# Split MLP activations in two copies by pair parity, made batch by batch in mid-pair

### Which function is being tuned?

```python
def _L0_cond_ref(x, c, ...):          # x: 32 x 128 x 576, float32
    ...
    x = x + gate_msa[:, None, :] * o                       # attention half of the block
    h2 = modulate(rmsnorm(x, g2, D), scale_mlp, shift_mlp) # h2 = n * (1 + scale) + shift
    m = jax.nn.gelu(h2 @ fc1_w.T + fc1_b, approximate=True) @ fc2_w.T + fc2_b
    x = x + gate_mlp[:, None, :] * m
    return x
```

### What does the change do?

`h` holds one batch. `h_hi` and `h_lo` exist twice; a pair reads the copy of its parity, and the other is written for the next pair. Each batch gets its `h_hi` one tile after its modulation (after the gelu of tiles 7 and 14) and its `h_lo` one tile later (after `act_lo` of tiles 8 and 15). Nothing of it is left at the end of a pair. The loop over 14 pairs becomes one over 7 double pairs, and TensorE waits for both halves ahead of the first `fc1` of a pair, not within it.

```diff
-        h = sb("h2", [P, KT, 2, T], F32)
+        h = sb("h2", [P, KT, T], F32)
+        h_hi = (h0_hi, sb("h1_hi", [P, KT, 2, T], F32R))
+        h_lo = (h0_lo, sb("h1_lo", [P, KT, 2, T], F32R))
...
         def run_pairs(eng, pair):
-            pair(0, True, False)
-            with eng.Fori(1, PAIRS - 1) as p:
-                pair(p, False, False)
-            pair(PAIRS - 1, False, True)
+            pair(0, 0, True, False)
+            with eng.Fori(0, PAIRS // 2 - 1) as two:
+                pair(2 * two + 1, 1, False, False)
+                pair(2 * two + 2, 0, False, False)
+            pair(PAIRS - 1, 1, False, True)
...
-                    if m == 0 and n == len(hi_passes) and not (isinstance(p, int) and p == 0):
-                        pe.wait_ge(h_split, p)
                     ins = nc.tensor.matmul(f_ps[:, m % 2, 0:2 * T], weights[w][:, at, :] if k == KF else weights[w][:, at, k, :],
-                                           a[:, k, :, :], start=(n == 0), stop=(n == len(passes) - 1))
+                                           a[parity][:, k, :, :], start=(n == 0), stop=(n == len(passes) - 1))
...
                 if not first:
-                    pe.wait_ge(h_hi_made, p)
+                    pe.wait_ge(h_hi_made, 2 * p)
+                    pe.wait_ge(h_split, 2 * p)
...
-            def modulate(b, i):
+            def modulate(b):
                 act.wait_ge(x_t, b - 1)
+                if not isinstance(b, int) or b >= 3:
+                    act.wait_ge(h_split, b - 2)
...
-            def h_hi_of(p):
-                act.wait_ge(h_made, p * (2 * KT))
-                act.wait_ge(f_done, p * MT)
-                nc.scalar.activation(h_hi[:, :, :, :], h[:, :, :, :], ACT.Copy).then_inc(h_hi_made, 1)
+            def h_hi_of(b, parity, i):
+                act.wait_ge(h_made, KT * (b - 1))
+                nc.scalar.activation(h_hi[parity][:, :, i, :], h[:, :, :], ACT.Copy).then_inc(h_hi_made, 1)
...
-                                modulate(2 * p + 2 + i, i)
-                if not last:
-                    h_hi_of(p + 1)
+                                modulate(2 * p + 2 + i)
+                            if m == MODULATE_AT[i] + 1:
+                                h_hi_of(2 * p + 2 + i, 1 - parity, i)
...
-            def h_lo_of(p):
-                dve.wait_ge(h_hi_made, p)
-                nc.vector.tensor_tensor(h_lo[:, :, :, :], h[:, :, :, :], h_hi[:, :, :, :].bitcast(F32), ALU.subtract
-                                        ).then_inc(h_split, 1)
+            def h_lo_of(b, parity, i):
+                dve.wait_ge(h_hi_made, b - 1)
+                nc.vector.tensor_tensor(h_lo[parity][:, :, i, :], h[:, :, :], h_hi[parity][:, :, i, :].bitcast(F32),
+                                        ALU.subtract).then_inc(h_split, 1)
...
-                if not last:
-                    h_lo_of(p + 1)
+                            if m == MODULATE_AT[i] + 2:
+                                h_lo_of(2 * p + 2 + i, 1 - parity, i)
                 dve.wait_ge(z_step, p * MT + MT)
```

More of the change, by code:

```diff
@@ L1163, in mlp_stage @@
 def mlp_stage(nc, fc1_wt, fc1_bt, fc2_wt, gate2_d, x1_d, x1g_d, out, coef, ident, minus_half,
-              h_hi, h_lo, first_tiles):
+              h0_hi, h0_lo, first_tiles):
     with ExitStack() as ctx:
@@ L1289, in x_transposed, with fc1 @@
                 last.then_inc(x_t, 1)
[L1292 to L1296, removed]
+            passes = [(0, h_hi, k) for k in range(KF)] + [(1, h_hi, k) for k in range(KF)] + [(2, h_hi, KF)]
+            passes += [(0, h_lo, k) for k in range(KF)] + [(2, h_lo, KF)]
+            def fc1(m, parity):
                 weights, at = tile_at(m)
                 for n, (w, a, k) in enumerate(passes):
-                    if m == 0 and n == len(hi_passes) and not (isinstance(p, int) and p == 0):
-                        pe.wait_ge(h_split, p)
                     ins = nc.tensor.matmul(f_ps[:, m % 2, 0:2 * T], weights[w][:, at, :] if k == KF else weights[w][:, at, k, :],
-                                           a[:, k, :, :], start=(n == 0), stop=(n == len(passes) - 1))
+                                           a[parity][:, k, :, :], start=(n == 0), stop=(n == len(passes) - 1))
                 ins.then_inc(f_done, 1)
@@ L1313, in fc2, with pair @@
                 ins.then_inc(z_step, 1)
-            def pair(p, first, last):
+            def pair(p, parity, first, last):
                 if not first:
-                    pe.wait_ge(h_hi_made, p)
+                    pe.wait_ge(h_hi_made, 2 * p)
+                    pe.wait_ge(h_split, 2 * p)
                 for m in range(MT + 1):
@@ L1323, in pair @@
                             pe.wait_ge(gelu_done, p * MT + m - 1)
-                        fc1(p, m)
+                        fc1(m, parity)
                     if m >= 1:
@@ L1345, in square_x @@
                 nc.scalar.activation(x_flat[:, 0:D], xin[:, 0:D], ACT.Square, accum_out=xss[:, :]).then_inc(x_squared, 1)
-            def modulate(b, i):
+            def modulate(b):
                 act.wait_ge(x_t, b - 1)
+                if not isinstance(b, int) or b >= 3:
+                    act.wait_ge(h_split, b - 2)
                 for k in range(KT):
-                    nc.scalar.activation(h[:, k, i, :], x_flat[:, k * P:(k + 1) * P], ACT.Identity,
+                    nc.scalar.activation(h[:, k, :], x_flat[:, k * P:(k + 1) * P], ACT.Identity,
                                          bias=coef[:, 2, k, bass.ds(b, 1)], scale=coef[:, 3, k, bass.ds(b, 1)]
                                          ).then_inc(h_made, 1)
-            def h_hi_of(p):
-                act.wait_ge(h_made, p * (2 * KT))
-                act.wait_ge(f_done, p * MT)
-                nc.scalar.activation(h_hi[:, :, :, :], h[:, :, :, :], ACT.Copy).then_inc(h_hi_made, 1)
+            def h_hi_of(b, parity, i):
+                act.wait_ge(h_made, KT * (b - 1))
+                nc.scalar.activation(h_hi[parity][:, :, i, :], h[:, :, :], ACT.Copy).then_inc(h_hi_made, 1)
             def w_hi(m):
```

### What does the profiler show before the change?

The page is one execution under the profiler, slowest core; times in us unless marked ns, Lnnn a source line. Parts: engine busy times, 40 slices in busy tenths (PEclk is TensorE's granted clock), DMA queues, the critical chain, the costliest instruction groups (busy, mean ns, idle before and its releaser), DMA issues.

```text
span 1847.8 us, 40019 instructions
## 1 busy us (share of the span) xinstructions
PE 1777.9 (96%) x13868; PEld 1694.3 (92%) x13868; DVE 1037.8 (56%) x2587; ACT 842.5 (46%) x2134; POOL 524.2 (28%) x678
## 2 busy tenths in 40 slices
PE   6999999999999999996999999999999999999998
PEld 3799989899999999886999999999999999999998
DVE  4888888888888888884733323332233223332332
ACT  4776667776776667764622222222222222222211
POOL 2356566555555565550000000000000000000000
PEclk9999999999999999997999999999999999999999
DMA  9412223222222222226411101110111011101110
GB/s 269 126 48 69 77 77 77 77 68 60 77 68 72 77 77 77 77 64 185 137 48 50 45 13 51 45 45 13 51 45 45 13 51 45 45 16 48 45 39 13
DMA packets 73142, 120.96 MB, mean 65 GB/s; under 512 B 8064, under 2 KB 29708, under 8 KB 73104
## 3 DMA queue, kind: packets, MB, share of 16 engines
q1 hardware_dynamic: 73104, 120.47, 22.0%
HBM read 91.91 MB, written 28.53 MB: 65 GB/s over the span
## 4 chain that ended last, share of the span: by engine, by line
PE 46%; issue 3%; SPq 2%; DVE 2%; DMA 1%; ACT 0%; POOL 0%; POOLq 0%; DVEq 0%; ACTq 0%
PE z_ps L1311 23%; PE f_ps L1301 22%; DVE act_lo L1419 1%; PE x_ps L1288 1%; SPq L114 1%; SPq L110 1%; DMA x_in<-x_after_attention 0%; ACT act_f L1374 0%; DVE act_hi L1417 0%; SPq L116 0%; DMA res<-x_after_attention_biased 0%; POOL res L1453 0%; DMA out_dram<-res 0%; SPq L1251 0%; POOLq L1165 0%
## 5 line engine op out<-in xcount | busy, mean ns | idle before, releaser
L1374 ACT ACTIVATE act_f<-f_ps,fc_b 128x256 f32<-128x256 f32 x288 | 136.5, 474 | 717.4 <-PE f_ps L1301 685.9
L1417 DVE CAST act_hi<-act_f 128x256 fp32r<-128x256 f32 x288 | 86.2, 299 | 633.6 <-ACT act_f L1374 633.4
L1107 POOL TENSOR_TENSOR rpow<-ssg,minus_half 128x8 f32<-128x8 f32 x128 | 222.4, 1737 | 327.2 <-DVE ssg L1009 327.2
L1311 PE MATMUL z_ps<-w_hi_other,act_hi 128*128 128x288 f32 x1024 | 220.2, 296 | 1.4 <-DVE act_lo L1419 1.4
L1311 PE MATMUL z_ps<-w_hi_other,act_lo 128*128 128x288 f32 x1024 | 220.3, 296 | 0.0
L1311 PE MATMUL z_ps<-w_lo_other,act_hi 128*128 128x288 f32 x1024 | 219.0, 294 | 0.0
L746 ACT ACTIVATE pr<-ts_ps,neg_max 128x128 f32<-128x128 f32 x512 | 145.4, 367 | 105.5 <-DVE neg_max L964 105.5
L1453 POOL TENSOR_TENSOR res<-res,gate 128x576 f32<-128x576 f32 x32 | 45.6, 1446 | 489.5 <-DVE gate L1434 489.5
L1301 PE MATMUL f_ps<-h_hi,w_hi_other 128*128 128x256 f32 x1024 | 166.9, 285 | 2.9 <-DVE w_lo_other L135 2.9
L1301 PE MATMUL f_ps<-h_lo,w_hi_other 128*128 128x256 f32 x1024 | 164.6, 283 | 0.0
L1311 PEld LDWEIGHTS z_ps<-w_lo_other,act_hi 128*128 128x128 f32 x1024 | 164.6, 189 | 0.0
(11 more groups left out here) (181 smaller groups left out, 3981.5 us busy)
## 6 DMA issues: line engine op xcount, KB each, us to landing
xin<-x_dram SPq DMA_DIRECT2D x32, 288.0 KB, 2.8
xres<-x_dram SPq DMA_DIRECT2D x32, 288.0 KB, 2.9
gate<-gate_msa_rows SPq DMA_DIRECT2D x32, 288.0 KB, 3.9
gb_all<-gated_fc_bias_rows SPq DMA_DIRECT2D x32, 288.0 KB, 4.7
x_after_attention<-x SPq DMA_DIRECT2D x32, 288.0 KB, 2.1
x_after_attention_biased<-x1g SPq DMA_DIRECT2D x32, 288.0 KB, 2.1
res<-x_after_attention_biased SPq DMA_DIRECT2D x32, 288.0 KB, 4.1
gate<-gate_mlp_rows SPq DMA_DIRECT2D x32, 288.0 KB, 4.4
```

Of the source, the lines that this page charges most:

```text
L1107: nc.gpsimd.tensor_tensor(rpow[:, :], ssg[:, :], minus_half[:, :], ALU.pow).then_inc(qk_pow, 1)
L1311: ins = nc.tensor.matmul(z_ps[:, i, c, 0:NH], a[:, m % 2, tok], w[:, at, c * NH:(c + 1) * NH], start=(m == 0 and n == 0), stop=(m == MT - ...
L1374: nc.scalar.activation(act_f[:, :], f_ps[:, m % 2, 0:2 * T], ACT.Gelu_apprx_tanh, bias=fc1_b[:, m:m + 1]).then_inc(gelu_done, 1)
L1417: nc.vector.tensor_copy(act_hi[:, m % 2, :], act_f[:, :]).then_inc(act_hi_made, 1)
```

### How fast was the old version?

| what | value |
| --- | --- |
| time, median of 3 runs | 1852.29 us (1851.66 to 1858.0) |
| span of the profiled execution | 1847.8 us |
| TensorE matmul busy | 1777.9 us, 96% of the span |
| VectorE busy / ScalarE busy / GpSimd busy | 56% / 46% / 28% |
| chain that ended last: `fc2` (L1311) / `fc1` (L1301) | 23% / 22% of the span |
| gelu (L1374), 288 times | 474 ns each; idle before it 717.4 us, 685.9 of it until `fc1` |
| instruction queues | 22 packets, 0.36 MB and 16 packets, 0.13 MB |

### What did the forecast say?

TensorE was taken to set the pace, busy 60.29 of 61.20 us a pair, leaving about 15 us idle over 16 pairs. 1852.3 us, minus nothing, plus about nothing, gave 1852 us, 8 in 10 between 1845 and 1859.

### What happened to the run time?

The edit cost 0.7% of the run time.

The changed kernel takes 1865.06 us (median of 4 runs, 1862.31 to 1866.21) where the kernel before takes 1851.97 us beside it: a ratio of 1.007, 95% interval 1.0055 to 1.0084. It is slower by 13 us. The profiled executions have spans of 1863.4 and 1847.8 us, 15.6 us apart.

The account below looks back on a forecast made before the run.

Parts of the forecast that it names:

- the sum: Whole kernel: 1852.3 us before, minus nothing for waits removed, plus about nothing for work added in mid-pair, giving 1852 us.
- the strongest way to be slower: TensorE's doubled loop body: a 1.2 us issue gap at 15 pair starts, 18 us on top, 1870 us; slower 0.12.
- moving h_lo buys nothing: VectorE's end of a pair: gate multiplication still waits for TensorE's last fc2 (0.15 us idle before), so starts no earlier.
- the work in mid-pair falls into slack: Mid-pair: halves of some 0.65 and 0.75 us go to ScalarE and VectorE, busy 14.53 and 18.60 of 61.20 us.
- act_lo is held up while GpSimd adds: Pair start: act_lo takes 1.52 us during GpSimd's residual addition, against a 483 ns mean; both stay in place.

### Why was the prediction wrong?

**The main cause.** The change doubles the body of TensorE's loop from 984 to 1964 instructions, and at that length the code is loaded again in every round: 86 instruction packets of 16.4 KB instead of 22. At each of the six jumps back TensorE stands 2.0 to 2.4 us without an instruction, and after four of them the granted clock is at its lower level for 3.4 us more. That is 15.0 us of the 15.6 us between the profiled spans, 13 us in the runs. The kernel before with nothing changed but that loop lost as much (1863.82 us, 1.0075 times the time before), and the change with TensorE's pairs written out instead of looped gave 14.3 of the 15.0 us back. With the same loop over two pairs, but matmuls left out until its body had 1548 or 1260 instructions, no gap and no loading in the rounds were left.

**The step that failed** is the sum, "1852.3 us, minus nothing, plus about nothing". It counted engine work that moves and waits that might fall, and gave the longer code no term; the term measured 15.0 us in the looped pairs. The prediction did name it, as the strongest way to be slower: a gap of 1.2 us at 15 pair starts, 1870 us. The kind was right, the size wrong in each factor: a gap of about 2.3 us and not 1.2, six times (one jump for each further round of a seven-fold loop) and not 15, with a clock loss of about 1.4 us at four of them, and 0.9 us off each time for the wait for the first tile's `act_lo` (the low part of the gelu's output) that the gap covers. That 1870 us lies near the 1865 measured is luck: these errors cancel. The 1.2 us was no price for missing code either: it was a weight load's idle time at 1785.71 us, and the matmul behind it waited 0.99 us for `act_lo`, as at other pair starts. And this way got only a chance of 0.12, for a loss over 0.5%. The page of before had what was needed to ask further: an instruction queue with 22 packets while a loop of 14 pairs ran meant that the body was held somewhere, not that its length is free; a seamless jump at one length is no evidence for twice that length.

**How the longer code costs time.** In the kernels that loop, gaps at the jumps and loading in the rounds came together: both at a body of 1964 instructions, neither at 984, 1260 or 1548. The Trainium skill, "Runtime: NRT & Kernel Launch", section "Instruction fetch mechanics", says that instructions are refilled in blocks of 16 KiB in sequence, and that a taken branch to a block outside the current window of two blocks waits for a DMA. The packets of 16.4 KB and the gaps at the jumps agree; the window of two does not, since a body of 1548 instructions, an estimated 6 blocks by the page's 256 instructions a block, jumped back with no loading. The page gives TensorE room for 2048 instructions; here a body of 1964 was loaded anew in every round, and one of 1548 was not, so by these runs a body has to stay below the page's figure, by how much is open. The page's remark that kernels prefer full unrolling also agrees: written out, TensorE loaded 27 packets in 450 us without a gap.

**What was right: moving h_lo buys nothing.** The prediction held that with h_lo gone from VectorE's end of a pair, the gate multiplication behind it starts no earlier, since it waits for TensorE's last fc2. In the trace after, its wait for TensorE grew from 0.15 to 2.05 us, and the wait of the next fc2 for act_lo is about 0.91 us as before at the pair starts in mid-loop. The change with TensorE's pairs written out took 857.34 us for 14 pairs, the kernel before 856.68 us.

**What was right: the work in mid-pair falls into slack.** The prediction gave nothing for the halves of h_hi and h_lo that ScalarE and VectorE now make in mid-pair. They made no wait of TensorE in either run of the change with all its matmuls: the only waits of TensorE for an engine are those for act_lo at pair starts.

**What was right: act_lo is held up while GpSimd adds.** The reading rested on one row, an act_lo of 1.52 us that ran into GpSimd's residual addition. In the changed kernel a late TensorE moves act_lo out of that addition at six pair starts, and there it takes 0.42 us. The Trainium skill, "SBUF — State Buffer", section "SBUF: two separate sides", says that VectorE, in an instruction with two SBUF inputs, and GpSimd share a port pair as an exclusive lock; the two durations agree with it, though the port itself was not tested.

### What carries over to other kernels?

The length of a loop's body can be a cost of its own on the engine with the most instructions: before a loop is unrolled by two (for parity, say), count the busiest engine's instructions, compare with a body known to run without reloading, and after the change look at the instruction queue's packets on the page. Where the doubled body doesn't fit, write the pairs out on that engine alone, or keep the body at one pair; here a straight run of code cost nothing visible and a jump to code not at hand about 2 us and often the clock. And work that sits before a wait for another engine is already free: see who ends the wait before moving it.

### What did the runs show that was not expected?

- A body of 1964 TensorE instructions is loaded again at every round, and more than its own length: 37 packets of 16.4 KB in the 450 us from 1030 to 1480 us make 10 in a round of 125 us, where the same pairs written out took 27. For bodies of 1260 and 1548 there were none. Lengths between 1548 and 1964 were not tried.
- A gap of 2.3 us in TensorE's work can cost some 1.4 us more through the clock: after four of six such gaps the granted clock fell to its lower level for 3.4 us. After the other two (2.0 and 2.4 us) it did not, and there a second gap in issue of 0.25 and 0.51 us followed some 20 matmuls later. The kernel before with the loop over two pairs shows the same split, three and three. Which of the two follows, and why, is open.
- An "issue" in front of a weight load need not be missing code. With the pairs written out such a row counts 13 waits, 15.2 us in all, at the 13 pair starts where the matmuls wait for act_lo. Missing code showed as "issue" in front of the matmul too.
